# Copying patches row by row while their image is still being made, without GpSimd

**Trace summary.** How to read it: one execution, slowest core, us unless ns; L and a number is a source line. 1 busy time by engine, 2 the same in 40 slices (tenths; PEclk the granted TensorE clock), 3 DMA queues, 4 the chain that set the end, 5 groups by cost and what they waited for, 6 DMA issues and landing times. The chain is left out here.

```text
span 2273.2 us, 31017 instructions; the slowest of 8 cores (2262.1 to 2273.2 us)
## 1 busy us (share of the span) xinstructions
PE 1830.8 (81%) x11734; PEld 1010.0 (44%) x11734; DVE 1734.7 (76%) x1321; ACT 1153.9 (51%) x1987; POOL 1297.2 (57%) x635
## 2 busy tenths in 40 slices
PE   7897436888787878878888886758678999889998
PEld 3332123445454444444454442234223333368886
DVE  2798437999999999999999994459456776345666
ACT  3575344665748566675747641300113666635554
POOL 0142228999999999999999992115000111234563
PEclk9898758999999999999999998978889999999999
DMA  2368994361825345272725415394700000000000
GB/s 62 90 223 241 251 190 110 82 192 38 225 56 142 122 95 178 68 214 75 211 71 137 152 47 173 114 198 87 74 0 1 2 2 2 1 1 4 8 8 11
DMA packets 124754, 224.87 MB, mean 99 GB/s; under 512 B 55464, under 2 KB 62240, under 8 KB 124288
## 3 DMA queue, kind: packets, MB, share of 16 engines
q1 hardware_dynamic: 124608, 222.90, 37.9%
HBM read 151.86 MB, written 71.00 MB: 98 GB/s over the span
## 5 line engine op out<-in xcount | busy, mean ns | idle before, releaser
L733 POOL TENSOR_TENSOR b_hid<-b_hid,b_c_row 128x1024 f32<-128x1024 f32 x240 | 565.4, 2361 | 72.5 <-ACT b_carry L786 50.9
L879 PE MATMUL b_p_op<-b_diag_b,b_dtx_t 128*128 128x128 f32 x3072 | 401.2, 285 | 157.7 <-DVE b_hid L840 151.4
L879 PEld LDWEIGHTS b_p_op<-b_diag_b,b_dtx_t 128*128 128x128 f32 x3072 | 366.1, 195 | 322.5 <-DVE b_hid L840 177.3
L723 POOL TENSOR_TENSOR b_inp<-ahead_room,b_b_row 128x1024 f32<-128x1024 f32 x192 | 453.5, 2362 | 9.2 <-DMA b_b_row<-row_scratch 9.2
L927 PE MATMUL b_p_y<-b_hid,kept_ident 64*64 64x512 f32 x3072 | 375.8, 600 | 7.7 <-POOL b_hid L733 6.8
L840 DVE TENSOR_TENSOR_SCAN b_hid<-b_decay,b_carry,b_p_op 128x1024 f32<-128x1024 f32 x144 | 336.3, 2335 | 10.1 <-PE b_p_op L879 8.6
L840 DVE TENSOR_TENSOR_SCAN b_hid<-b_p_op,b_carry,b_inp 128x1024 f32<-128x1024 f32 x144 | 336.5, 2337 | 0.0
L786 ACT ACTIVATE b_carry<-b_hid 128x1 f32<-128x1 f32 x384 | 76.2, 199 | 346.8 <-DVE b_hid L840 343.2
L1634 DVE TENSOR_REDUCE g_part_max<-g_p_x 128x1 f32<-128x1024 f32 x128 | 153.7, 1216 | 87.2 <-PE g_p_x L1745 87.2
L782 ACT ACTIVATE b_decay<-ahead_room,ahead_a_neg 128x1024 f32<-128x1024 f32 x192 | 217.7, 1134 | 0.0
L782 ACT ACTIVATE b_p_op<-ahead_room,ahead_a_neg 128x1024 f32<-128x1024 f32 x192 | 211.6, 1102 | 0.1
(11 more groups left out here) (217 smaller groups left out, 2665.3 us busy)
## 6 DMA issues: line engine op xcount, KB each, us to landing
b_c_row<-row_scratch SPq DMA_DIRECT2D x80, 512.0 KB, 17.8
b_b_row<-row_scratch SPq DMA_DIRECT2D x64, 512.0 KB, 17.8
xs_scratch<-a_xs SPq DMA_DIRECT2D x16, 768.0 KB, 7.1
dt_scratch<-a_dt SPq DMA_DIRECT2D x16, 768.0 KB, 7.4
dtx_scratch<-a_dtx SPq DMA_DIRECT2D x16, 768.0 KB, 6.7
ahead_room<-dt_scratch SPq DMA_DIRECT2D x24, 512.0 KB, 5.8
ahead_room<-dtx_scratch SPq DMA_DIRECT2D x24, 512.0 KB, 4.8
ahead_room<-xs_scratch SPq DMA_DIRECT2D x24, 512.0 KB
```

Of the source, the lines that this page charges most:

```text
L723: pool.tensor_tensor(inp[:, turn % NI, :], dtx[:, g % 2, :], b_row[:, i, :], ALU.mult).then_inc(s["input_pool"], 1)
L733: pool.tensor_tensor(h, h, c_row[:, i, :], ALU.mult).then_inc(s["product_pool"], 1)
L879: mm = pe.matmul(p_op[:, u % NS, block_of(b)], dtx_t[:, g % 2, block_of(b)], diag_b[:, k, block_of(b)], start=True, stop=True)
```

**Starting point.**

| what | value |
|---|---|
| time before, median of 3 runs | 2277.14 us (2274.1 to 2282.03) |
| profiled execution, slowest of 8 cores | 2273.2 us |
| the other cores of that execution | 2262.1 to 2270.8 us |
| TensorE busy / VectorE busy over the whole span | 81% / 76% |
| last eviction into `xc` starts, us from the span's start | 1464.27 |
| VectorE's 24 copies, first start and total | 1464.99, 18.50 us |
| GpSimd's four copies, first start and total | 1465.14, 10.55 us |
| mean granted TensorE clock 1420 to 1465 / 1476 to 1497 | 1.00 / 0.50 |

**Computes.**

```python
# end of layer 0
out = (out_fwd + out_rev) * 0.5 + x_flat
# start of layer 1: 1x1 convolution, then overlapping patches for 4, 8 and 12 windows a side
xc = _conv1x1(x, w1, b1)                         # 64 channels, 64 x 64 image
for nw in WINDOWS:                               # 4, 8, 12
    s = H // nw                                  # step 16, 8, 5
    k = s + H % nw                               # patch side 16, 8, 9
    hi = (jnp.arange(nw) * s)[:, None] + jnp.arange(k)[None, :]
    patches = xc[:, :, hi][..., hi]
    u3 = patches.transpose(0, 1, 3, 5, 2, 4).reshape(N, C * k * k, nw * nw)
    u4 = u3.reshape(-1, C, k, k)
    a = _se(_conv1x1(u4, w2, b2), wse1, wse2) + _dwconv3x3(u4, wpos, bpos)
    ...
```

**Modification.** A copy now takes one row of patches (all their pixel rows) and not one pixel row of all patches. Such a row of patches needs the image only from its lowest tile upwards, and since tiles are made from the last to the first, it can be copied when its lowest tile has been evicted. The patches of 4 windows are four copies of 64x1024, those of 8 windows eight of 64x512, both on VectorE inside the tile loop; those of 12 windows are twelve of 64x972, eleven on ScalarE behind the eviction of their lowest tile and one (row 0) on VectorE at the end. In VectorE's loop, step T forms the gated product of tile T, adds the residual of tile T-1 and copies for tile T-3. GpSimd copies nothing. The order of stores and loads stays.

```diff
-        def cutting(copy, j, rows):
+        def lowest_tile(j, r):
+            return r * STEP[j] * IMG // TT
+
+        def cut_row(copy, j, r):
             n, k, st = WINDOWS[j], SIDE[j], STEP[j]
             src0 = xc[CB:, :] if j == 1 else xc[0:CB, :]
             d0 = flat[j]
-            for i in rows:
-                src = bass.AP(src0.tensor, src0.offset + i * IMG, [src0.ap[0], [st * IMG, n], [1, k], [st, n]])
-                dst = bass.AP(d0.tensor, d0.offset + i * k * n * n, [d0.ap[0], [n, n], [n * n, k], [1, n]])
-                copy(dst, src).then_inc(s[f"cut{j}"], 1)
+            src = bass.AP(src0.tensor, src0.offset + r * st * IMG, [src0.ap[0], [IMG, k], [1, k], [st, n]])
+            dst = bass.AP(d0.tensor, d0.offset + r * n, [d0.ap[0], [k * n * n, k], [n * n, k], [1, n]])
+            copy(dst, src).then_inc(s[f"cut{j}"], 1)
...
-                hold(sp, s["sp_go"], s[f"cut{j}"], SIDE[j])
+                hold(sp, s["sp_go"], s[f"cut{j}"], WINDOWS[j])
...
         def _(act):
...
-            act.wait_ge(s["conv"], NT)
-            cutting(lambda o, i: act.activation(o, i, ACT.Copy), 2, range(0, 5))
+                ready = [r for r in reversed(range(1, WINDOWS[2])) if lowest_tile(2, r) == tile(c)]
+                if ready:
+                    act.wait_ge(s["conv"], c + 1)
+                for r in ready:
+                    cut_row(lambda o, i: act.activation(o, i, ACT.Copy), 2, r)
...
         def _(pool):
...
-            pool.wait_ge(s["conv"], NT)
-            pool.sem_inc(s["pool_go"], 1)
-            cutting(lambda o, i: pool.tensor_scalar(o, i, 1.0, 0.0, ALU.mult, ALU.add), 2, range(5, SIDE[2]))
...
         def _(dve):
...
-            for T in range(NT + 1):
+                c = T - 3
+                if active(c):
+                    dve.wait_ge(s["conv"], c + 1)
+                    for j in range(2):
+                        for r in range(WINDOWS[j]):
+                            if lowest_tile(j, r) == tile(c):
+                                cut_row(dve.tensor_copy, j, r)
+
+            for T in range(NT + 3):
                 step(T)
-            dve.wait_ge(s["conv"], NT)
-            for j in range(2):
-                cutting(dve.tensor_copy, j, range(SIDE[j]))
+            cut_row(dve.tensor_copy, 2, 0)
```

More of the change, by code:

```diff
@@ L982, in mamba_output_and_cut @@
                                         "mm", "out", "mm_c", "conv", "cut0", "cut1", "cut2",
-                                        "padded", "sp_go", "pool_go")}
+                                        "padded", "sp_go")}
         block = ctx.enter_context(nc.Block())
```

**After the run.** Run time stayed within half a per cent, down by 0.48%.

The median went from 2277.14 us to 2267.73 us. The ratio is 0.9952, with a 95% interval of 0.9934 to 0.9970, which is 10.9 us less (7 to 15). The executions in which the cores of one die ran at a lower granted clock are left out of every ratio.

What follows compares the result with a forecast made beforehand. The prediction took the next stage to be held by the DMA chain beginning with the first patch store, which would go out near 1469.4 instead of 1479.22: 2277.1 - 9.8 = 2267.3 us, 2262 to 2274 in 8 cases of 10.

Steps and rivals of the forecast that it cites:

- GpSimd slowed VectorE's copies: Before the first store: VectorE's 256-element copies averaged 1936 ns beside GpSimd's copies, 512-element ones 620 ns afterwards; the change removes this.
- One copy of at most 1.2 us stands ahead of the store: Behind the last eviction: one VectorE copy of 1024 elements remains before the first store, at most twice 620 ns.
- The last eviction comes 3 us later: End of the tile loop: three ScalarE copies, about 1.9 us each, move the last eviction about 3 us later, near 1468.
- The rest of the loop hides the copies: Tile loop: VectorE's copies add at most 1.9 us a tile, ScalarE's 3.8; both fit in TensorE's 7.6 us.
- The way by which the time would have risen: Tile loop: VectorE copies postpone the next gated product by 4 us; on four tiles 16 us return, giving 2283.5 us.
- The DMA chain keeps its length: From the first store to the next stage: the 18 us chain stays, its transfers already following each other closely.

**Why the prediction was right.**

**The main cause.** Everything later hangs on the store of the first patches. Before the change VectorE made sixteen copies between the last eviction and that store, and four of them lasted 2.7 us instead of 0.37 because GpSimd copied beside them; after it VectorE makes one. The store went out 15.0 us behind the start of the last eviction before the change and 1.8 us behind it after, 13.1 us less. ScalarE's copies put the last eviction 2.9 us later. The remaining 10.2 us are the measured gain: the next stage's first sum came 10.3 us sooner, and the kernel took 2267.7 instead of 2277.1 us (10.9 us less by the ratio, 7 to 15).

**GpSimd slowed VectorE's copies.** This step held. With GpSimd's copies given to ScalarE and VectorE and the order left as it was, a VectorE copy of 256 elements took 369 ns instead of 952 on average, and eviction to store fell from 15.0 to 5.6 us. With GpSimd's copies cut into halves, the copies beside them lasted up to 1545 ns instead of 2729: each waits for one GpSimd copy. With GpSimd's copies left in place and only VectorE's made early, a copy of 1024 elements that started 0.16 us ahead of GpSimd took 1059 ns, the 512 elements behind it 2852, and GpSimd's first copy 3309 where its undisturbed ones took 2504. The Trainium skill ("SBUF — State Buffer", Who interferes with whom) states that a VectorE copy in its two-port mode and a GpSimd operation take a shared pair of ports as a lock, and that "Issue order, not op shape, decides who blocks". The traces agree: whichever engine started second waited for the first. They do not show the mode in which a copy ran.

**One copy of at most 1.2 us stands ahead of the store.** It took 1.05 us.

**The last eviction comes 3 us later, because three ScalarE copies stand between the last three evictions.** It came 2.9 us later. The three copies took 5.8 us (2.03 + 3.78), and 2.8 us of them went into the two gaps between those evictions in which ScalarE had been idle before the change (1.42 us each). With the copies for 12 windows taken out of ScalarE's loop the stretch up to it was 65.0 us, that of the kernel before (65.3), so these copies are the whole price.

**The rest of the loop hides the copies.** It does: in the loop the evictions stayed 7.6 us apart (1450.94, 1458.54, 1466.14), as before the change. The way by which the time would have risen, a gated product postponed by 4 us on each of four tiles and 16 us lost, did not happen. VectorE did wait for evictions, 2.15 us a tile and not the 2.8 assumed, and the last gated product started 48.5 us behind the first one instead of 45.7. But it was finished 3.3 us before TensorE came to it (1453.40 + 1.76, against 1458.43), so nothing reached the evictions.

**The DMA chain keeps its length.** The first load of `u[0]` was issued 7.0 us behind the store in both kernels, and the sum started 10.4 us (before) and 10.3 us (after) behind that. The reason given, that the transfers already follow each other closely, was not tested.

What the forecast did not separate is the share of each part, and the runs show that they don't add up. Taking GpSimd's copies away in the old order brings 9.4 of the 13.1 us up to the store, and 9.9 of the 10.3 us up to the sum, because it leaves the last eviction where it was. So the new order as built, with ScalarE's copies in the loop, adds only 0.5 us to that. Making VectorE's copies early with GpSimd still copying brings all of the 13.1 us (1.9 us from eviction to store), and the sum 13.8 us sooner than before the change, because then only one VectorE copy stands ahead of the store, and it starts before GpSimd. Keeping GpSimd idle was not what this gain needed. In whole-kernel time these variants can't be told from the change itself (2265.8 and 2268.0 us; 13.7 us less by the ratio, 8 to 20).

The time came out right to 0.4 us (2267.3 forecast), closer than the 7 to 15 us of the interval allow one to claim.

**What to carry to other kernels.**

Look for the DMA that a whole stage hangs on and count only what stands between its last input and its issue; work moved in front of that input was free here as long as what it postponed was still ready when the engine that paces the loop came to it (3.3 us were left). When a short VectorE copy lasts several times as long as its neighbours, look at what GpSimd ran in those microseconds, and compare the duration with that of one GpSimd instruction. Work that is moved into an engine which also evicts the last tiles is paid there as soon as it exceeds that engine's idle time between them: 5.8 us of copies cost 2.9 us here.

**What the hardware showed unexpectedly.**

VectorE's copy of 64x972 in the kernel after took 1884 ns, but one of 64x1296 in the run with GpSimd's copies given away, out of the same image, with the same step between neighbouring elements, took 1336 ns: 0.52 against 0.97 elements per ns. The larger is 12 rows of patches with one pixel row each, the smaller one row of patches with 9 pixel rows. In the trace's record of the instructions the outermost counts are 12 in source and destination for the larger, and 9 in the source and 81 in the destination for the smaller (its 9 x 9 destination rows lie at one even distance and stand there as one dimension). The Trainium skill ("VectorE: DVE Perf Modes", Mode 2×_2P) gives as a condition of the two-port mode "outermost non-unit dim even (or odd and equal for src and dst)". The fast copy meets it and the slow one does not; that the mode is the reason was not tried.

A smaller thing: beside VectorE's copies GpSimd needed 2672 ns for 1296 elements on average (the kernel before), and 2504 ns once VectorE was done (GpSimd copying as before, VectorE's copies made early). By that difference GpSimd lost about 0.17 us a copy beside VectorE's short ones, while each of those lost about 2.3 us beside GpSimd (2.7 instead of 0.37).
